# Loading and splitting the experts' weights earlier, with a reordered first stage and filler products, in a gated two-layer attention and expert kernel

**Profiler page.** One profiled execution on the slowest core, in us unless ns is written; L12 is line 12 of the kernel. 1 busy time (PEld: TensorE's weight loads), 2 busy tenths in 40 slices (PEclk: granted clock), 3 DMA queues, 4 the chain that ended last, 5 costly groups with the idle time before them and its releaser, 6 DMA issues. The chain is left out here.

```text
span 737.7 us, 15590 instructions
## 1 busy us (share of the span) xinstructions
PE 590.7 (80%) x5555; PEld 527.1 (71%) x5555; DVE 542.5 (74%) x1117; ACT 348.6 (47%) x865; POOL 250.2 (34%) x253
## 2 busy tenths in 40 slices
PE   4559999899624799999966999998662999999950
PEld 3238999799513688888865899987661889989940
DVE  5958898668995699999882778886568764555537
ACT  2256776523135545554432656555154555555520
POOL 2536767800200000000010556665202475555420
PEclk9999999999955799999996899999655899999985
DMA  8020000030000000000000000000394122222229
GB/s 233 4 65 1 4 2 3 2 118 0 1 0 0 1 1 1 0 1 1 1 1 0 2 2 2 2 4 2 119 381 149 46 80 79 79 74 80 70 73 308
DMA packets 27637, 36.75 MB, mean 50 GB/s; under 512 B 4024, under 2 KB 22265, under 8 KB 27438
## 3 DMA queue, kind: packets, MB, share of 16 engines
q1 hardware_dynamic: 23822, 25.56, 10.7%
q0 software_dynamic: 3744, 10.23, 4.5%
HBM read 26.47 MB, written 9.31 MB: 49 GB/s over the span
## 5 line engine op out<-in xcount | busy, mean ns | idle before, releaser
L940 POOL TENSOR_TENSOR rstd<-mv,eps_col 128x16 f32<-128x16 f32 (+2 forms) x6 | 1.3, 209 | 263.1 <-DVE mv L472 263.1
L970 POOL TENSOR_TENSOR p_lo<-prob,p_hi 128x616 f16<-128x616 f32 x64 | 87.1, 1362 | 5.1
L964 POOL CAST p_hi<-prob 128x616 f16<-128x616 f32 x64 | 44.6, 696 | 68.3 <-ACT prob L1093 68.3
L1021 POOL DMA_INDIRECT y_rows<-rn,dst_row x39 | 43.1, 1106 | 54.8 <-DVE rn L889 53.6
L1093 ACT ACTIVATE prob<-prob 128x616 f32<-128x616 f32 x64 | 45.9, 718 | 32.9 <-DVE prob L575 32.9
L1101 ACT ACTIVATE pT<-ps 128x512 f32<-128x512 f32 (+1 forms) x96 | 46.8, 522 | 25.8 <-PE ps L1426 25.4
L575 DVE TENSOR_TENSOR prob<-ps,smax 128x308 f32<-128x308 f32 x128 | 55.3, 474 | 2.2
L1017 POOL DMA_INDIRECT xin<-x_rows,src_row x39 | 38.2, 979 | 52.6 <-DVE dst_row L856 41.0
L461 DVE CAST ehT_hi<-ehid 128x512 fp32r<-128x512 f32 x39 | 16.6, 427 | 53.0 <-ACT ehid L1317 52.7
L570 DVE TENSOR_REDUCE smax<-ps 128x8 f32<-128x616 f32 x64 | 50.5, 790 | 0.8 <-PE ps L1410 0.8
L1303 ACT ACTIVATE eh<-ps 128x512 f32<-128x512 f32 x39 | 23.3, 597 | 57.6 <-PE ps L1342 57.5
(11 more groups left out here) (282 smaller groups left out, 2013.9 us busy)
## 6 DMA issues: line engine op xcount, KB each, us to landing
el_w<-in_L_ffn_W_dram SPq DMA_DIRECT2D x16, 512.0 KB, 9.8
eh_w<-y_rows SPq DMA_DIRECT2D x16, 256.0 KB, 5.9
x_sb<-in_x_dram SPq DMA_DIRECT2D x4, 512.0 KB, 8.1
x_rows<-rn SPq DMA_DIRECT2D x4, 512.0 KB, 10.1
out_dram<-x_sb SPq DMA_DIRECT2D x16, 128.0 KB, 3.6
stage<-in_L_xattn_W_dram SPq DMA_DIRECT2D x2, 512.0 KB, 3.9
eb<-in_L_ffn_b_dram SPq DMA_DIRECT2D x1, 1024.0 KB, 10.0
w<-in_L_ffn_w_down_dram SPq DMA_DIRECT2D x1, 704.0 KB, 7.8
```

The costliest lines, as they stand in the source:

```text
L964: pool.tensor_copy(p_hi[:, t % 2, c], prob[:, t % 2, c]).then_inc(s["hi"], 1)
L970: pool.tensor_tensor(p_lo[:, t % 2, c], prob[:, t % 2, c], p_hi[:, t % 2, c], ALU.subtract).then_inc(s["lo"], 1)
L1021: pool.indirect_dma_start(y_rows, bass.IndirectOffsetOnAxis(ap=dst_row[:, j:j + 1], axis=0), ey[:, j % YRING], None) .then_inc(y_out[j % Y ...
```

**Timings so far.**

- runs, median (lowest, highest): 739.69 us (739.12, 741.12)
- profiled execution: 739.43 us, span of its instructions 737.7 us, mean granted PE clock 0.899
- busy PE, PEld: 590.7 us (80%), 527.1 us (71%)
- busy DVE: 542.5 us (74%)
- busy ACT, POOL: 348.6 us (47%), 250.2 us (34%)
- chain that ended last: PE 33%, DVE 8%, DMA 2% of the span in its longest pieces
- weights of the experts: 16 DMAs of 512 KB, 9.8 us from issue to landing in the median

**Computes.**

```
x: (2, 1024, 256) f32; ctx: (2, 77, 192); 16 heads of 16
x = x + tanh(g_xattn[0]) * L0_xattn(layernorm(x), ctx, ...)       # attention, then relu(out@W1+b1)@W2+b2
x = x + tanh(g_ffn[0])   * L0_ffn(layernorm(x), ...)              # fp4-quantised gate/up/down, 704 wide
x = x + tanh(g_xattn[1]) * L1_xattn(layernorm(x), ctx, mask, ...) # attention, then out@Wo
x = x + tanh(g_ffn[1])   * L1_ffn(layernorm(x), gate, W1, b1, W2, b2)

def L1_ffn(x, ...):                      # 8 experts, the best 2 of them for each row
    raw = softmax(x @ gate); mask = one_hot(top_k(raw, 2)).sum
    g = mask*raw / sum(mask*raw)
    h = relu(x @ W1[e] + b1[e]);  out = h @ W2[e] + b2[e]     # W1 256x512, W2 512x256
    return sum_e g[e] * out[e]
```

**Change tried.** In the second attention SP loads experts 0, 1 and 2 ahead of barrier 6; ACT and POOL split them there in quarters, one quarter each tile. After the barrier experts 3, 4 and 5 take the place of 0, 1 and 2, and the subtractions of 6 and 7 stand in the router's chain on DVE; the expert loop has none. In the first stage loads are reordered, ACT and PE part the values (PE subtracts a part by a product with a negative identity), DVE takes 6 of ACT's 20 blocks, POOL two of the three `lo` halves, and the row moments and `rstd` are made in four groups of four tiles, three of them within the first attention. PE gets products of 512 columns that nothing reads (`keep_warm`) in four places. Buffers are laid out so that `el_w` lies beyond the attention's tiles; `xin` takes rows of `rn`.

```diff
-HIGH_AT = (7, 10, 13)
+SOON = 4; ACT_BLOCKS = 14; EARLY_E = 3; PIECES = 4; HIGH_AT = (6, 9, 12)
 # SP: ctxT, wk, bk, then k_mask, ident, head_mask, then wv, bv, c_spread, Wq, Wo, bq, x (c_sel is no longer loaded)
             barrier(sp, 5)
+            for e in range(EARLY_E):
+                load_expert(e)
             barrier(sp, 6)
-            load_expert(0), load_expert(1), load_expert(2)
+            load_expert(3), load_expert(4), load_expert(5)
...
-            for e in range(3, EXPERTS):
+            for e in range(6, EXPERTS):
                 load_expert(e)
 # DVE, first stage: head_mask copies first; keys of both layers; then
-            for n in range(2): ... five chained instructions a value block ... v3_ready
+            dve.wait_ge(ld["x0"], 16)
+            for t in range(SOON): moments(t)
+            aggregate(0, last=SOON)
+            dve.wait_ge(act_done, 1); lo half of the first split
             for g in range(B): for j in range(PT): at = g * PT + j
-                    if at < TILES: moments(at)
                     ... ins = dve.tensor_tensor(dst, src, hm, ALU.mult)
+                    if at >= ACT_BLOCKS: the second layer's block too
 # DVE, first attention
                     step(k)
+                    if n == 0 and k == -2: moments of tiles 4..7, aggregate(0, first=SOON, last=2 * SOON)
+                    if n == 0 and k in (0, 1, 3, 4): two moments
+                    if n == 0 and k in (1, 4): aggregate of the next four tiles
 # DVE, router and expert loop
-            for e in range(len(HIGH_AT)):
+            for e in range(EARLY_E, EARLY_E + len(HIGH_AT)):
                 weights_low(e)
             ... both[...] .then_inc(rt["both"], 1)
+            weights_low(6)
             ... meta[...] .then_inc(rt["meta"], 1)
+            weights_low(7)
-                if j + len(HIGH_AT) < EXPERTS:
-                    weights_low(j + len(HIGH_AT))
 # POOL
+            def early_rows(g):    # rstd (power) and shift_a of four tiles
+                inverse_deviation(0, g + 1, first=SOON * g, last=SOON * (g + 1))
+                shift_rows(0, 0, 2 * g + 1, first=SOON * g, last=SOON * (g + 1))
+            pool.wait_ge(kp["kT_ready"], 2)     # then all eight spread_keys, early_rows(0), lo halves 1 and 2
             barrier(pool, 1)
+            early_rows(1)
             mlp_weights(0, w1_hi, w1_lo)
             both_halves(0)
 # in both_halves, tile t
+                    if n == 0 and t in (3, 6): early_rows(2 + t // 6)
                     low_half(n, t - 1, 1), high_half(n, t, 0), low_half(n, t, 0), high_half(n, t, 1)
+                    if n and 4 <= t < 16: el_w[:, e, piece] -= eh_w[:, e, piece]      # 128x512
 # ACT
+            casts of v3 part 0 as v_ready comes; after the three hi halves, parts 1 and 2 after kp["rest"]
                     act.wait_ge(kp["c_ready"], at + 1)      # only for at < ACT_BLOCKS
 # ACT, attention, end of step t
+                    if n and 3 <= t < 15: eh_w[:, e, piece] = el_w[:, e, piece]       # 128x512
 # PE
+            keys: ps[:, 4 * n + hf] for both layers, no wait for DVE
+            value_block(g), value_less(g - 1, 0); then value_less(g, 1): ps -= part, by a product with -1
+            def keep_warm(bank, count):    # count products of 128 x 512 columns, ones by ones
             attention(0)
+            pe.drain(); keep_warm(0, 6); wait for barrier 2
+            keep_warm(6, 12), f_transpose(0), f_xlow(0), keep_warm(6, 1), f_transpose(1), ...
             attention(1)
+            pe.drain(); keep_warm(0, 10); wait for barrier 6
                 r_transpose(t)
+                keep_warm(5, 1)
             pe.wait_ge(rt["meta"], 1)
+            keep_warm(4, 10)
             x_transpose(0)
+            keep_warm(4, 1)
```

More of the change, by code:

```diff
@@ L56 @@
 PICKS = TOPK * TILES
-HIGH_AT = (7, 10, 13)
+EARLY_E = 3
+PIECES = 4
+HIGH_AT = (6, 9, 12)
+ATT_REST = 720
 EPS = 1e-5
@@ L482, in _ @@
             assert ch.n == 6
-            dve.wait_ge(ld["const"], 64)
+            dve.wait_ge(ld["const"], 48)
+            dve.wait_ge(kp["zero"], 1)
+            for j in range(PT):
+                dst = vbd[:, :, :, j, 0, :].rearrange("p a b (s c) -> p (a b) s c", c=SLOT)[:, :, :, HD]
+                ch.done(dve.tensor_copy(dst, bcast(head_mask[:, j, :], 1, 2 * B)))
             for n in range(2):
@@ L502, in _ @@
                             ch.done(spread_keys(dve, n, hf, b, hi))
[L503 to L517, removed]
+            dve.wait_ge(ld["x0"], 16)
+            for t in range(SOON):
+                moments(t)
+            aggregate(0, last=SOON)
+            hi, lo, at = splits[0]
+            dve.wait_ge(act_done, 1)
+            ch.done(dve.tensor_tensor(lo, stage[:, at], two_parts(hi), ALU.subtract))
             for g in range(B):
@@ L627, in attention @@
                         aggregate(3, last=EARLY)
+                    if n == 0 and k == -2:
+                        dve.wait_ge(ld["x1"], 48)
+                        for t in range(SOON, 2 * SOON):
+                            moments(t)
+                        aggregate(0, first=SOON, last=2 * SOON)
+                    if n == 0 and k in (0, 1, 3, 4):
+                        for t in range(8 + k // 3 * 4 + k % 3 * 2, 10 + k // 3 * 4 + k % 3 * 2):
+                            moments(t)
+                    if n == 0 and k in (1, 4):
+                        g = 2 + k // 4
+                        aggregate(0, first=SOON * g, last=SOON * (g + 1))
             attention(0)
@@ L948, in _ @@
                         spread_keys(pool, 1, hf, b, hi)
[L949 to L955, removed]
+            early_rows(0)
+            for n, (hi, lo, at) in enumerate(splits):
+                if n:
+                    pool.wait_ge(act_done, n + 1)
+                    pool.tensor_tensor(lo, stage[:, at], two_parts(hi), ALU.subtract)
             barrier(pool, 1)
@@ L973, in both_halves @@
                 for t in range(TILES):
+                    if n == 0 and t in (3, 6):
+                        early_rows(2 + t // 6)
                     if t:
@@ L978, in both_halves @@
                     high_half(n, t, 1)
+                    if n and 4 <= t < 4 + EARLY_E * PIECES:
+                        e, piece = (t - 4) // PIECES, (t - 4) % PIECES
+                        pool.wait_ge(mo["hi"], t - 3)
+                        ins = pool.tensor_tensor(el_w[:, e, piece], two_parts(el_w[:, e, piece]), two_parts(eh_w[:, e, piece]), ALU.subtract)
+                        if piece == PIECES - 1:
+                            ins.then_inc(mo["weights"], 1)
                 low_half(n, TILES - 1, 1)
@@ L1042, in _ @@
                 act.activation(hi, stage[:, at], ACT.Copy).then_inc(act_done, 1)
-            act.wait_ge(ld["const"], 64)
-            act.activation(ident_h[:, :], ident[:, :], ACT.Copy)
-            act.activation(neg_ident[:, :], ident[:, :], ACT.Copy, scale=-1.0)
+            for part in range(1, 3):
+                for g in range(2 * B):
+                    act.wait_ge(kp["rest"], 2 * B * (part - 1) + g + 1)
+                    act.activation(v3[:, g, part], ps[0:M, V_BANK[g], 0:D], ACT.Copy)\
+                        .then_inc(kp["cast"] if part == 1 else kp["v3_ready"], 1)
             act.wait_ge(ld["bias"], 48)
@@ L1371, in _ @@
                     for n, (ready, used) in enumerate((("b_ready", "b_used"), ("c_ready", "c_used"))):
-                        if at >= 2:
+                        if at >= 2 and not (n and at - 2 >= ACT_BLOCKS):
                             pe.wait_ge(kp[used], at - 1)
@@ L1480, in attention @@
                     step(k)
+            def keep_warm(bank, count):
+                for _ in range(count):
+                    pe.matmul(ps[:, bank].rearrange("p (a n) -> p a n", a=4), ones_b[:, :], bcast(ones_b[:, :], 1, 4), start=True, stop=True)
             attention(0)
-            barrier(pe, 2)
+            pe.drain().then_inc(bar, 1)
+            pe.wait_ge(rt["const"], 1)
+            keep_warm(0, 6)
+            pe.wait_ge(bar, 10)
             def up(c, par):
@@ L1647, in _ @@
             attention(1)
-            barrier(pe, 6)
+            pe.drain().then_inc(bar, 1)
+            keep_warm(0, 10)
+            pe.wait_ge(bar, 30)
             def r_transpose(t):
```

137 lines of the change are left out of this document (82 added, 55 removed).

**Forecast.** Bounds: PE in the attentions, PE's wait for DVE in the first stage, PE at clock 0.50 and DMA in the router. Terms -7.9 + 5.2 - 2.5 + 0 + 4.4 - 2.0 = -2.8 gave 736.9 us median, range 732.0 to 743.0.

**Effect.** The kernel now needs 0.88% less time.

The changed kernel takes 734.0 us (median of 10 runs, 732.44 to 737.77) against 740.25 (10 runs, 738.71 to 742.96): ratio 0.9912, interval 0.989 to 0.9934. Its profiled execution took 734.02, span 732.3, against 739.43 and 737.7. The forecast was 736.9, range 732.0 to 743.0, faster by 2.8; it is faster by some 6 in the medians and by 5.4 in the two profiles.

What follows compares the result with a forecast made beforehand.

Steps and rivals of the forecast that it cites:

- First stage, -7.9: Before the first attention: reordered loads, value parts on ACT and PE, and shared blocks save 7.9 us, bounds -4 to -10.
- attention starts at 37 to 40: Sign for the end of the first stage: the first attention starts at 37 to 40 us instead of 46.1.
- Rival 3: First stage: hand-offs of the value parts take as long as DVE's chain did, stage -4, total 740.8; chance 0.14.
- First attention, +5.2: First attention: moved moments and deviations delay the first p_hi by 2.9 us and later tiles; +5.2, bounds +1 to +8.
- The insertions and DVE's moments: First attention: POOL's deviations at tiles 3 and 6 cost 1.45 and 0.5 us, DVE's moments 0.3.
- MLP, -1.2: MLP's start: six filler products keep PE's clock up, so 18 products run faster; -1.2 us, bounds -1.8 and +0.6.
- fp4 layer, -1.3: Ahead of the fp4 layer: 12 fillers in PE's idle time gain 1.3 us, between 0 and 4.29.
- Second attention, 0: Second attention: early expert copies and subtractions hide in ACT's and POOL's room; 0 us, far end +3.
- Router, +4.4: Router: DVE's chain is later by 2.4 us for expert 6's weights and 2.0 for expert 7's; +4.4.
- Rival 4: Router: expert 6's weights land early since 3 MB left the queue, 1.5 us less, total 735.4; chance 0.08.
- Rival 1: Router: PE stays at 1.2 GHz in spite of the fillers, 5.6 us over the forecast, 742.5; chance 0.17.
- Expert loop, -2.0: Expert loop: four slots without weight subtractions save 1.6 us, fillers before the first slot 0.4; -2.0.

Runs made afterwards that it cites:

- experiment 1: Changed kernel with POOL's split of the MLP's first weights moved ahead of the second four rows' deviations: 729.6 us, ratio 0.9865.
- experiment 3: Changed kernel with all twelve moved moments in DVE's wait for the first q_lo, POOL's last two deviation groups ahead of its first tile: 729.4 us, ratio 0.9834.
- experiment 2: Changed kernel with 14 filler products on PE ahead of the first attention's first transposes, POOL's queue unchanged: 731.8 us, ratio 0.9879.
- experiment 5: Changed kernel with DVE's subtractions for experts 6 and 7 moved from the router's chain to the expert loop's first two slots: 727.8 us, ratio 0.9826.
- experiment 7: Changed kernel with PE's value products made to wait for ACT's copy of the spreading table, a pause behind the keys: 739.1 us, ratio 0.9991.
- experiment 4: Changed kernel without the filler products before and in the router: 731.5 us, ratio 0.9888.
- experiment 12: Changed kernel with edits of experiment 3 and experiment 5, no fp4-layer fillers, four fillers ahead of PE's keys: 720.4 us against the kernel before, ratio 0.9742.

**Why the prediction was right, and where not.**

The sign and the range held; the steps were sound in kind, and four sizes were off. That the sum came out so near is partly luck: the first stage won 6.9 more than forecast, beyond the term's own bounds of -4 to -10, and the other stages together gave 4.3 of that back.

- **First stage, -7.9 against -14.8: the largest miss.** "The value blocks ran from 14.46 to 24.04, 9.6 us": I kept this duration, with 0.9 for subtractions, where it measured 6.1 (9.26 to 15.4). It was a duration at 1.2 GHz, and I did not ask whether the clock would rise without PE's wait. That is 4.4 of the 6.9 missed. Where the clock stayed low in the unpaused kernels, the same stretch took 9.9 and the attention started at 34.5 to 35.0 (some -11.4). The remaining 2.5 are small: keys 1.0 earlier than I had them, the hand-offs 4.25 instead of 5.2, the blocks 10.2 instead of 11.0, the tail 0.3 more. (The terms I gave for the hand-offs add up to 5.7 and not 5.2: 0.7, 1.8 and eight casts of 0.4. The eight casts took 2.26 in a row.) The sign "attention starts at 37 to 40" failed at either clock. Rival 3, slow hand-offs, is out.
- **First attention, +5.2 against +7.3.** The first `p_hi` came 2.7 later, predicted 2.9, but only 1.65 of that is POOL's queue (experiment 1); in the other 1.0 POOL waits for ACT's exponential. The insertions and DVE's moments: some 2.3 between experiments 1 and 3, predicted 2.25, but at tile 3 (1.00 of wait) and in DVE (0.68 of PE's wait for `attn` at 76.93), not in POOL's insertion at tile 6. Missing was PE's clock: I counted its wait as a shift and not as a reason for 0.50 afterwards: 2.1 in experiment 2.
- **MLP, -1.2 against -1.2.** After the six fillers 18 products take 2.2 instead of 3.6, and the first starts 0.2 later behind the barrier:

```profile
141.30:145.00 3.70, 3.70 (x33) 3.67 (x32) 1.30 (x3) 1.35 (x4) 0.32 (x2) 1.00 0.66 201
```

- **fp4 layer, -1.3 against +0.2.** The 12 fillers end 1.81 us before the first transposes, and the clock is 0.50 again when the layer's first products run:

```profile
226.30:228.00 1.70, 1.64 (x4) 0.58 (x5) 0.47 (x1) 1.09 (x2) 0.00 (x0) 0.50 0.00 0
228.00:230.70 2.70, 2.63 (x9) 0.90 (x7) 1.90 (x5) 1.12 (x3) 0.00 (x0) 0.73 0.00 0
...
236.00:239.50 3.50, 3.50 (x13) 3.50 (x13) 1.32 (x2) 2.65 (x4) 0.00 (x0) 0.50 0.00 0
```

  With fillers the stretch from the first transposes to the third took 11.3 to 12.8 in eleven profiles, without them 11.6 to 12.8 in three: they decide nothing that these runs can tell.
- **Second attention, 0.** The two spans from its start to `wg_e` differ by no more than 0.1; ACT's and POOL's quarters of the experts hide, as the room in the earlier trace rows said.
- **Router, +4.4 against +4.5.** Both terms were right (+2.6 and +1.9), and experiment 5 takes them back. Rival 4, an early expert 6, is out: it landed 24.8 us after `wg_e`, where expert 3 had landed at 24.5. Rival 1 did not come about in this profile (clock 0.99), and its price was wrong. Where the clock fell half way in spite of the fillers, with the same chain (experiments 3 and 7), `tiles_of` comes 28.5 after `wg_e`, where it comes at 29.0 in the changed kernel; without fillers (experiment 4) the clock is 0.50 throughout, and the time did not rise either, since DVE's wait hides PE's.
- **Expert loop, -2.0 against -1.7.** From `pick_id` to the read-back 149.75 instead of 151.41. The four slots paid their 1.6; the fillers ahead of the first slot gave none of their 0.4.

The Trainium skill (TensorE: Matmul & The Clock Gate, Part 1: The HAM clock gate) says that being busy releases the lower clock. The first stage agrees in six of the ten profiles without a pause and without fillers ahead of the keys, and the fillers of experiment 12 do too. The other four, and the router, do not agree with it alone: 17.0 of 17.0 us busy at 0.50 without fillers, and a fall to 0.50 with fillers half way in experiment 5.

What stays open: why the clock of the value products and of the router differs between kernels whose work there is the same. With fillers the logits came at 17.5 to 17.8 in five profiles and at 20.5 to 21.2 in six. Both profiles with fillers ahead of the keys had all value products at 2.4 GHz, and six of the ten without them and without a pause had most of them so; that is in favour of the longer run of work, and too few to show it.

**What to carry to other kernels.**

When a wait goes or comes on PE, price the products behind it at both clocks and take the difference as a bound; a duration read from a row holds only at that row's clock. Work moved off a critical stage should go where its new engine waits anyway: here 12 moments and 3 groups of deviations cost 7.3 us ahead of the softmax's hand-offs and 1.0 in an idle stretch of the same attention. Filler products paid here where they ran up to the very start of the work behind them (MLP, experiment 2) and nothing else, like expert 6's DMA in the router, ended last.

**What was not expected of the hardware.**

- The granted clock in the records is 1.00 for the whole first 17 us, while the same four value products take 1.89 at 9.26 and 1.09 at 11.67, and 1.85 to 1.99 from end to end in the kernel before. In the first stage the durations tell the clock, the records do not.
- The router's clock fell with PE at work: 1.00 until 530.6, then 0.50 with 9.16 of 9.40 us busy (experiment 5).
- Behind a wait of 3.38 us the clock was 0.50 for 5 us, behind one of 1.14 at the same place (experiment 1) it stayed at 1.00, as it did with the long wait filled with products (experiment 2).
